# The order of the first loads, of the branch on q_gain, and of one norm, in a two-attention transformer block

**Profile.** The page is one execution under the profiler, slowest core; times in us unless marked ns, Lnnn a source line. Parts: engine busy times, 40 slices in busy tenths (PEclk is TensorE's granted clock), DMA queues, the critical chain, the costliest instruction groups (busy, mean ns, idle before and its releaser), DMA issues.

```text
span 3205.5 us, 79515 instructions
## 1 busy us (share of the span) xinstructions
PE 3056.6 (95%) x27332; PEld 2430.5 (76%) x27332; DVE 2326.1 (73%) x5980; ACT 1813.0 (57%) x3717; POOL 488.0 (15%) x1048
## 2 busy tenths in 40 slices
PE   5789999999999999999999999999999999999977
PEld 4567778777778777778777777777777777777755
DVE  4467777777877777877777777777777777777654
ACT  1255555666655566555566555566555566655554
POOL 4011111111111111111011111011111011111110
PEclk8799999999999999999999999999999999999998
DMA  1000000000000000000000000000000000000000
GB/s 63 8 10 17 16 4 11 16 16 16 16 16 2 13 16 16 16 16 2 13 16 16 16 16 2 13 16 16 16 16 2 13 16 16 16 16 3 14 10 16
DMA packets 42116, 44.86 MB, mean 14 GB/s; under 512 B 2640, under 2 KB 41424, under 8 KB 42064
## 3 DMA queue, kind: packets, MB, share of 16 engines
q1 hardware_dynamic: 42064, 44.20, 4.5%
HBM read 21.12 MB, written 16.78 MB: 12 GB/s over the span
## 4 chain that ended last, share of the span: by engine, by line
PE 76%; DVE 11%; issue 6%; ACT 4%; POOL 1%; DVEq 0%; ACTq 0%; DMA 0%; POOLq 0%; SPq 0%
PE Q L374 15%; PE HID L424 12%; PE Y L445 12%; PE Q L565 9%; PE Q L833 4%; PE Q L603 4%; PE Q L598 3%; PE HID L382 3%; PE Q L847 2%; PE Q L616 2%; PE Q L580 2%; PE Q L767 2%; ACT f_hh L972 1%; DVE ff_xn L1295 1%; PE Q L854 1%
## 5 line engine op out<-in xcount | busy, mean ns | idle before, releaser
L971 ACT ACTIVATE f_r<-HID,b1c 128x512 f32<-128x512 f32 x512 | 353.1, 690 | 488.0 <-PE HID L424 364.8
L445 PE MATMUL Y<-w2t,f_hh 128*128 128x256 f32 x2048 | 542.3, 297 | 9.5 <-DVE f_hl L1309 7.2
L1309 DVE TENSOR_TENSOR f_hl<-f_r,f_hh 128x512 fp32r<-128x512 f32 x512 | 368.9, 721 | 238.4 <-ACT f_hh L972 236.7
L445 PE MATMUL Y<-w2t,f_hl 128*128 128x256 f32 x2048 | 512.6, 283 | 0.0
L424 PE MATMUL HID<-ff_xh,w1t 128*128 128x512 f32 x1024 | 430.4, 420 | 16.0 <-DVE ff_xl L1301 15.1
L445 PEld LDWEIGHTS Y<-w2t,f_hh 128*128 128x128 f32 x2048 | 389.2, 190 | 62.0 <-DVE f_hl L1309 27.7
L424 PE MATMUL HID<-ff_xl,w1t 128*128 128x512 f32 x1024 | 407.2, 398 | 0.0
L445 PEld LDWEIGHTS Y<-w2t,f_hl 128*128 128x128 f32 x2048 | 390.6, 191 | 4.1
L972 ACT ACTIVATE f_hh<-HID,b1c 128x512 fp32r<-128x512 f32 x512 | 351.9, 687 | 0.0
L1411 DVE TENSOR_TENSOR a_s<-Q,cst 128x512 f32<-128x512 f32 x512 | 328.4, 683 | 31.2 <-PE Q L565 25.8
L565 PE MATMUL Q<-a_qz,a_kT 32*128 32x256 f32 x2048 | 296.5, 407 | 2.8 <-DVE a_s L1411 2.8
(11 more groups left out here) (190 smaller groups left out, 7007.0 us busy)
## 6 DMA issues: line engine op xcount, KB each, us to landing
x<-in_x SPq DMA_DIRECT2D x32, 512.0 KB, 4.3
out<-x SPq DMA_DIRECT2D x32, 512.0 KB, 3.1
b_vm<-b_v SPq DMA_DIRECT2D x64, 96.0 KB, 2.1
x<-in_w SPq DMA_DIRECT2D x2, 512.0 KB, 8.0
a_s<-in_w_qkv SPq DMA_DIRECT2D x1, 768.0 KB, 4.5
ff_xn<-in_w SPq DMA_DIRECT2D x1, 512.0 KB, 9.4
f_r<-in_w SPq DMA_DIRECT2D x1, 512.0 KB, 10.2
cst<-in_const SPq DMA_DIRECT2D x1, 389.0 KB, 5.0
```

What stands on the lines that cost most here:

```text
L445: mm = pe.matmul(Y[t // 2][:, (t % 2) * D:(t % 2 + 1) * D], h[:, fb % 2, t * P:(t + 1) * P], w2t[:, fb, :], start=False, stop=(fb == FB - ...
L971: act.activation(f_r[:, fb % 2, :], HID[fb % 2][:], ACT.Relu, bias=b1c[:, fb:fb + 1]).then_inc(f_rr, 1)
L1309: dve.tensor_tensor(f_hl[:, fb % 2, :], f_r[:, fb % 2, :], f_hh[:, fb % 2, :], ALU.subtract).then_inc(f_lo, 1)
```

**Starting point.**

| what | value |
|---|---|
| time, median of 3 runs | 3204.05 us (3196.79 to 3204.74) |
| the profiled execution, its own time | 3207.31 us |
| its span in the profile | 3205.5 us |
| TensorE busy | 3056.6 us (95%) |
| VectorE busy | 2326.1 us (73%) |
| ScalarE busy | 1813.0 us (57%) |
| GpSimd busy | 488.0 us (15%) |
| DMA that shifts V by 64 rows, 96 KB, issue to landing | 2.1 us |
| load of the gains, 8 KB, third in the queue, issue to landing | 6.1 us |
| last load of the weights (mixc, 2 KB), issued at 11.74 us, issue to landing | 7.3 us |
| first copy of an identity on VectorE, start / first operation after the seven others, start | 7.97 / 9.39 us |

**Task.**

```python
x = x + attn_a(layernorm(x), W_qkv, W_out)        # 16 heads, elu+1 features, causal cumulative sums
x = x + ffn(layernorm(x), W1, b1, W2, b2)         # relu(xn @ q(W1).T + b1) @ q(W2).T + b2
x = x + attn_b(layernorm(x), Wq, Wk, Wv, Wo,      # RMS norm of q and k, rotary, q * q_gain,
               q_gain, pair_mix)                  # window of 64, softmax, mixing of head pairs
x = x + ffn(layernorm(x), W1, b1, W2, b2)
# q(W) = clip(round(W / (mean|W| + 1e-5)), -1, 1)
```

**Change tried.** The load of `q_gain` becomes the first of all, with a semaphore of its own. VectorE waits for it alone, works out the flag, and every engine branches after this one preparation. The rounding of the QKV weights (ScalarE) and their low part (VectorE, `prepare_first`) are now in the branch: on VectorE between the statistics of the first norm and its application. The seven small preparations of constants (identities, masks, share, gains) stand at the end of `prepare_rest`. The SyncE queue waits until the first sequence has landed before it issues the FFN weights and all that follow. In `alone`, VectorE computes the low part of the FFN's norm right after the residual sum, then two low parts of hidden blocks, then the statistics of the next attention's norm, two more blocks, and its application.

```diff
         @block.sync
         def _(sp):
+            sp.dma_start(gains[:, 0:H], gain.partition_broadcast(P)).then_inc(gain_in, 16)
             sp.dma_start(st_a[:, 0:KB * 3 * D].rearrange("p (k n) -> p k n", k=KB),
                          w_qkv.rearrange("(k p) n -> p k n", p=P)).then_inc(loaded_first, 16)
             sp.dma_start(cst[:], const).then_inc(loaded_first, 16)
-            sp.dma_start(gains[:, 0:H], gain.partition_broadcast(P)).then_inc(loaded_first, 16)
...
             load(0)
+            sp.wait_ge(x_in, 16)
...
         @block.scalar
         def _(act):
-            act.wait_ge(loaded_first, 48)
-            act.activation(wqkv_h[:], ...).then_inc(rounded, 1)
+            def round_first():
+                act.wait_ge(loaded_first, 32)
+                act.activation(wqkv_h[:], ...).then_inc(rounded, 1)
...
+                round_first()
                 norm_hi(at, 0, Q)
                 round_rest()
...
         @block.vector
         def _(dve):
-            dve.wait_ge(loaded_first, 48)
-            dve.wait_ge(ones_set, 5)
+            dve.wait_ge(gain_in, 16)
             dve.tensor_reduce(wide_f[:, 0:1], gains[:, 0:H], X, ALU.max, ...)
...
-            dve.wait_ge(rounded, 1)
-            dve.tensor_tensor(wqkv_l[:], ..., wqkv_h[:], ALU.subtract).then_inc(prepared, 1)
+            def prepare_first():
+                dve.wait_ge(loaded_first, 32)
+                dve.wait_ge(rounded, 1)
+                dve.tensor_tensor(wqkv_l[:], ..., wqkv_h[:], ALU.subtract).then_inc(prepared, 1)
...
             def alone(own, src, carry, finish, stats, apply, lo, last):
...
                 if carry is not None:
                     finish()
+                f_norm_lo(own)
+                for k in range(2):
+                    f_lo_part(own, k)
                 if stats is not None:
                     stats()
+                for k in range(2, 4):
+                    f_lo_part(own, k)
+                if stats is not None:
                     apply()
-                f_norm_lo(own)
-                if own is not None:
-                    for k in range(FB if last else UPS):
-                        f_lo_part(own, k)
+                for k in range(4, FB if last else UPS):
+                    f_lo_part(own, k)
...
                 norm_stats(at, 0, x0, range(NT))
+                prepare_first()
                 norm_apply(at, 0, x0)
                 norm_lo(at, 0, Q)
                 prepare_rest()
```

More of the change, by code:

```diff
@@ L209, in build @@
                   (ff.xn[:].rearrange("p t d -> p (t d)"), f_r[:].rearrange("p b n -> p (b n)")))
-        loaded_first, loaded, setup, rounded, abs_sums, setup_pe, thr_set, quantised, prepared, ones_set = (sem(n) for n in (
-            "qkv_weights_loaded", "weights_loaded", "setup_steps", "weights_rounded", "abs_row_sums", "abs_sum_ready", "thresholds_ready",
+        gain_in, loaded_first, loaded, setup, rounded, abs_sums, setup_pe, thr_set, quantised, prepared, ones_set = (sem(n) for n in (
+            "gain_loaded", "qkv_weights_loaded", "weights_loaded", "setup_steps", "weights_rounded", "abs_row_sums", "abs_sum_ready", "thresholds_ready",
             "quantise_steps", "weights_prepared", "constants_set"))
@@ L253, in build @@
         N_LOADS = 10
-        N_PREPARED = 9
+        N_PREPARED = 1
         class Step:
@@ L941, in _ @@
         def _(act):
-            act.wait_ge(loaded_first, 48)
-            act.activation(wqkv_h[:], st_a[:, 0:KB * 3 * D].rearrange("p (k n) -> p k n", k=KB), ACT.Copy).then_inc(rounded, 1)
+            def round_first():
+                act.wait_ge(loaded_first, 32)
+                act.activation(wqkv_h[:], st_a[:, 0:KB * 3 * D].rearrange("p (k n) -> p k n", k=KB), ACT.Copy).then_inc(rounded, 1)
             def round_rest():
@@ L1226, in _ @@
         def _(dve):
-            dve.wait_ge(loaded_first, 48)
-            dve.wait_ge(ones_set, 5)
+            dve.wait_ge(gain_in, 16)
             dve.tensor_reduce(wide_f[:, 0:1], gains[:, 0:H], X, ALU.max, apply_absolute_value=True).then_inc(setup, 1)
-            dve.tensor_copy(ident_b[:], ident).then_inc(prepared, 1)
-            dve.tensor_copy(ident_r[:], ident).then_inc(prepared, 1)
             dve.wait_ge(setup, 1)
             dve.tensor_scalar(wide_f[:, 1:2], wide_f[:, 0:1], SAFE_SCORE / HD ** 0.5, None, ALU.is_le).then_inc(setup, 1)
-            dve.tensor_scalar(neg_ident[:], ident, -1.0, None, ALU.mult).then_inc(prepared, 1)
-            dve.tensor_copy(qfirst[:], C["qfirst"]).then_inc(prepared, 1)
-            dve.tensor_copy(qmask[:], C["qodd"]).then_inc(prepared, 1)
             dve.wait_ge(setup, 2)
             dve.tensor_scalar(wide_i[:], wide_f[:, 1:2], -1.0, 1.0, ALU.mult, ALU.add).then_inc(prepared, 1)
-            dve.tensor_scalar(share[:], ones_f[0:4 * BR, :], 1.0 / BR, None, ALU.mult).then_inc(prepared, 1)
-            dve.tensor_scalar(gains[:, 0:H], gains[:, 0:H], HD ** -0.5 * ROOT_SCALE, None, ALU.mult).then_inc(prepared, 1)
-            dve.wait_ge(rounded, 1)
-            dve.tensor_tensor(wqkv_l[:], st_a[:, 0:KB * 3 * D].rearrange("p (k n) -> p k n", k=KB), wqkv_h[:],
-                              ALU.subtract).then_inc(prepared, 1)
+            def prepare_first():
+                dve.wait_ge(loaded_first, 32)
+                dve.wait_ge(rounded, 1)
+                dve.tensor_tensor(wqkv_l[:], st_a[:, 0:KB * 3 * D].rearrange("p (k n) -> p k n", k=KB), wqkv_h[:],
+                                  ALU.subtract).then_inc(prepared, 1)
             def prepare_rest():
@@ L1265, in prepare_rest @@
                     dve.tensor_tensor(lo[:], src, hi[:], ALU.subtract).then_inc(prepared, 1)
-                dve.wait_ge(prepared, 13)
+                dve.wait_ge(prepared, 6)
                 for low in (slice(BR, 2 * BR), slice(3 * BR, 4 * BR)):
@@ L1274, in prepare_rest @@
                 dve.tensor_scalar(thr[:, 0:2], thr[:, 0:2], 0.5, None, ALU.mult).then_inc(thr_set, 1)
+                dve.wait_ge(ones_set, 5)
+                dve.tensor_copy(ident_b[:], ident).then_inc(prepared, 1)
+                dve.tensor_copy(ident_r[:], ident).then_inc(prepared, 1)
+                dve.tensor_scalar(neg_ident[:], ident, -1.0, None, ALU.mult).then_inc(prepared, 1)
+                dve.tensor_copy(qfirst[:], C["qfirst"]).then_inc(prepared, 1)
+                dve.tensor_copy(qmask[:], C["qodd"]).then_inc(prepared, 1)
+                dve.tensor_scalar(share[:], ones_f[0:4 * BR, :], 1.0 / BR, None, ALU.mult).then_inc(prepared, 1)
+                dve.tensor_scalar(gains[:, 0:H], gains[:, 0:H], HD ** -0.5 * ROOT_SCALE, None, ALU.mult).then_inc(prepared, 1)
             def norm_stats(n, turn, src, tiles):
```

**Effect.** New time over old: 0.9955, so close to no change.

| | before | after |
|---|---|---|
| median of 13 runs | 3203.75 us (3192.19 to 3208.42) | 3187.32 us (3180.11 to 3195.87) |
| ratio, 95% interval | 1 | 0.9955 (0.9941 to 0.9969) |
| profiled execution, span | 3205.5 us | 3178.6 us |
| TensorE busy | 3056.6 us | 3043.0 us |
| VectorE busy | 2326.1 us | 2330.1 us |

The change is worth 0.45% (0.31 to 0.59), 14.4 us of 3203.75 (9.9 to 18.9). The two profiled executions are 26.9 us apart, more than the ratio gives, so they can't be subtracted as a whole. The runs scatter with the granted TensorE clock: among the 13 of after, those whose mean clock was 0.988 took 3180.1 to 3183.3 us, those at 0.982 or 0.983 took 3193.5 to 3195.9. The two traces are compared stretch by stretch instead.

The account below looks back on a forecast made before the run. TensorE is 95% busy, but not the limit at the two ends where the change acts. The terms -7.5 + 1.0 - 4.3 - 5.8 = -16.6 gave 3187.5 us, range 3180 to 3198.

Parts of the forecast that it names:

- The lone norms: At the two lone FFN norms, `ff_xl` ends near 95.4, not 99.7 (-4.3), and starts right behind the residual sum (-5.8).
- the moved work fits into VectorE's idle time: At the lone FFNs, statistics and application fit into VectorE's idle time, as the 4.19 us ahead of the third block.
- The branch: At the start, gains loaded first let the branch begin near 4.7 instead of 12.2; first norm 7.5 us earlier.
- The rival that this code would come only behind the queued loads: At the start, statistics near 25.4: +6.3 and +1.0 instead of -6.5; with hidden blocks delayed, about 3207.7 us; slower 0.02.
- the rest of the start: Between first norm and feature map: constants +0.5 and later weights +0.5, so 1.0 against the 7.5 gained.
- late weights and constants: Weights starting later may hold `prepare_rest`, +0.5; seven constants ahead of the feature map, half hidden, +0.5.

Follow-up runs that it names:

- the first experiments: First four follow-up kernels (lone FFN order alone, start alone, quantisation later, constants earlier), against before run beside them, median 3200.46 us; ratios 0.9979, 0.9985, 0.9943, 0.9956.

**Why the prediction was right, and where its terms were off.**

The forecast was 3187.5 us and 16.6 us of gain; measured were 3187.32 us and a ratio of 0.9955, 14.4 us (9.9 to 18.9). The main cause of the faster kernel is the two lone FFN norms, those of FFNs that `alone` issues with no attention beside them and with the norm of the next attention to pass: with their new order alone, VectorE's low part of the norm ended 4.3 and 5.9 us sooner, and that kernel took 0.9979 of the time before (0.9965 to 0.9993). The second cause is the branch taken while the weights load: with the start alone the first FFN norm came 3.7 us sooner, and the ratio was 0.9985 (0.9972 to 0.9998). The order of the two causes rests on these landmarks; the two times, 6.7 us (2.2 to 11.2) and 4.8 us (0.6 to 9.0), don't tell which is larger.

**The lone norms: forecast 4.3 and 5.8 us, measured 4.3 and 5.9.** The low part of the FFN norm had waited behind statistics, a root on GpSimd and an application that belong to the next attention, though its own input was ready. From the application of the norm to the end of its low part it was 8.4 us before and 4.1 after; from the residual sum to that end 8.4 and 2.5. The forecast that the moved work fits into VectorE's idle time held at the second norm: in the kernel with this part alone VectorE still idled 0.70 us behind the statistics and 0.37 us behind the application before the next hidden block was there. At the first norm no idle time was left behind the application, and about 0.4 of the 4.3 us were lost.

**The branch: forecast 7.5 us, measured 8.6 at the first statistics (10.55 us against 19.17).** The forecast took the flag as ready near 3.8 us, 0.9 us more until the branch, and 7 us in it. The gains landed 2.6 us after their issue where the forecast had 2.1, the flag was ready at 3.93, and the empty time from there to the first operation was 6.62 us in all, so the term came out 1.1 us too small. The page "Runtime: NRT & Kernel Launch" of the Trainium skill, section "Instruction fetch mechanics", says that a taken branch outside the loaded window of code has to wait for the code to be brought in by a DMA. The trace agrees as far as it goes: 6.99 us of nothing on the chain before, 6.62 after; the loading itself has no line in it. The rival that this code would come only behind the queued loads was tested by issuing all loads at once, and the statistics started at 11.15 us.

**The step that was mis-sized is the rest of the start.** The forecast took 1.0 us off the 7.5, for late weights and constants, and so brought 6.5 us to the FFN. Measured at the first FFN norm were 3.1 us in the whole change and 3.7 with the start alone. Three things stood between the 8.6 us at the first statistics and the 3.1 us at the first FFN norm:

- The weights. The last load landed at 21.14 us, so VectorE's preparations started 6.6 us sooner and not 8.6: 2.0 us, where the forecast had 0.5. The constants took a further 1.7 us of VectorE (31.43 to 33.16). Neither is a cost in time by itself: without the wait for the first sequence, and with the constants moved into idle time, the ratios were 0.9953 and 0.9956.
- The TensorE clock, which the forecast left out. TensorE ran 12 products, then waited 2.72 us for the sum of |W| (0.67 before), and the granted clock fell to 0.50, the level of 1.2 GHz. The windows of after (us, busy of TensorE, its weight loads, VectorE, ScalarE and GpSimd, granted clock, DMA share, GB/s):

```profile
27.00:31.00 4.00, 3.53 (x10) 3.00 (x11) 3.90 (x7) 0.00 (x0) 0.00 (x0) 0.52 0.00 0
31.00:35.00 4.00, 4.00 (x24) 3.94 (x23) 3.38 (x12) 1.06 (x2) 3.06 (x2) 0.63 0.00 0
```

  The 36 products behind took 8.28 us instead of 5.74. With the sum moved behind them they took 5.9 us at a clock of 1.00, and 5.9 as well with all loads issued at once, where the idle time ahead of the sum was 0.71 us; this shows the cause. Later in the same attention the clock was at 0.50 in both kernels, and part of the loss came back there: in after TensorE reached its full clock again at about 61 us, before at about 68.
- VectorE against GpSimd. The quantisation started at 31.73 us instead of 38.34 and so ran beside VectorE's feature map, the products that make the elu+1 features of keys and queries: one product took 2.84 us where 0.69 is its length, and the four products that split the queries by parity 3.29 where they took 2.45 before. With the quantisation begun behind them, these took 0.69 and 1.67 us, and the last split ended 4.8 us sooner, 1.0 of it by an earlier start. How the time falls on the two depends on small shifts: with the old order of the lone FFN and the same start, that product began 0.3 us ahead of the GpSimd subtraction and took 0.69 us, but the four splits took 4.63. The page "SBUF — State Buffer" of the Trainium skill, section "Who interferes with whom", says that a VectorE instruction with two SBUF inputs contends with a GpSimd instruction that reads SBUF. The trace agrees for that product (37.90 to 40.74 us, beside a GpSimd subtraction from 37.84 to 40.19), and not for the two a_kT products at 33.16 us, which kept their length of 0.69 beside a GpSimd comparison listed from 31.73 to 34.70.

The local gains sum to 3.1 + 4.3 + 5.9 = 13.3 us, against 14.4 measured; the forecast of 16.6 had about 3.3 us too much, all of it in the start (6.5 against 3.1), and the interval is too wide to tell the two apart by time. That the median came within 0.2 us of the forecast is luck: the start gave half of its term, and the medians of the kernel before, measured twice, were themselves 3.3 us apart (3203.75 and 3200.46).

The profiled executions differ by 26.9 us: 9.4 us up to the end of the low part of the next attention's norm (`at_xl`, 106.80 us against 116.22), 7.7 us from there to the residual sum of sequence 30 (2979.9 us against 2987.6), though the change touches nothing there, 6.8 us from that sum to the end of the next `at_xl`, and 3.0 us behind it. That is 13.6 us more than the local gains, and much of it stands where the clock differed: from the end of the first lone `ff_xl` to the end of `at_xl` it was 0.73 before and 0.89 after (16.5 us against 14.4), and between 120 and 200 us 0.83 and 0.94. Windows of before, and then of after, with the same columns as above:

```profile
120.00:200.00 80.00, 66.51 (x586) 51.29 (x584) 51.76 (x133) 32.22 (x70) 9.47 (x20) 0.83 0.04 10
```

```profile
120.00:200.00 80.00, 66.45 (x664) 50.35 (x664) 58.15 (x159) 37.96 (x83) 11.46 (x26) 0.94 0.04 11
```

This is more than the luck of one execution, though each kernel has only one trace. Three other kernels with both parts (the quantisation later, the constants earlier, all loads issued at once) had 14.4 to 14.5 us behind the first `ff_xl`, and 2979.2 to 2980.1 us up to the sum of sequence 30. The lone order alone, the start alone, and the whole change with the sum of |W| moved had 16.6 to 16.9 us and 2983.4 to 2986.4. So in these traces the two parts together bring about 2 us at the first lone FFN, and a better clock in the first steps, that neither brings alone. How much of the measured 14.4 us this is stays open. It isn't all scatter of the clock: executions with the same mean clock of 0.985 took 3199.5 us before (mean of 7, beside the first experiments) and 3187.2 after (mean of 3).

**What to carry to other kernels.**

Work of the next stage that stands in an in-order queue ahead of a small operation whose input is ready costs the whole round trip of that work; look where an engine computes statistics, waits for another engine's root, and only then does what TensorE is waiting for. A head start at the very beginning shrinks on its way: here 8.6 us at the first operation were 3.1 at the first FFN, so size it at the last landmark that the change touches, with the load that lands last, the idle time that it opens on TensorE, and whom a freed engine now runs beside. When executions scatter by 15 us, compare landmarks inside the traces before the spans.

**What the runs showed of the hardware that was not expected.**

- A branch into code taken at 3.9 us cost 6.5 to 7.2 us until the first operation in all kernels with the early flag, about the same with 3.1 MB of further loads in the queue or without (7.18 and 6.62 us), and 8.0 us on VectorE before, where it ended its last preparation at 11.16 us, reading of the flag included.
- 2.7 us of idle TensorE ahead of the sum stood before a fall of the granted clock to 0.50 and 2.5 us more for 36 products: products of 128x512 took 0.40 us ahead of the wait and 0.63 behind it. With 0.7 us of idle time there (before, and with all loads issued at once) they took 0.63 us ahead of it and 0.40 behind it.
- In 22 to 24 us of after the profile gives a granted clock of 1.00, while products of 128x512 took 0.63 us, their length where it gives 0.50. The clock column of the first stretch isn't to be trusted alone; the length of a product is the check.
- A VectorE product of 0.69 us took 2.84 beside a GpSimd subtraction, and four products that split the queries by parity took 1.67 us with GpSimd idle and up to 5.37 with it busy. Two products of 0.69 us kept that length beside a GpSimd comparison.
